# Attention halves skewed by one unit, softmax bias on GpSimd, first normalisation moved into the key and value part

### What is the reference?

```python
def attention(x, cond):                      # x: layernormed tokens
    q = fq_sym((x @ Wq + bq) / sqrt(32), axis=-1)      # per token and head
    k, v = split(cond @ Wkv + bkv)
    k = fq_sym(k, axis=-1)
    v = fq_sym(v, axis=2)                    # one scale per column
    attn = fq_unsigned(softmax(q @ k.T), axis=-1)      # round(p / (max/255)) * max/255
    return (attn @ v) @ Wp + bp

x = x + attention(layernorm(x), ctx)
x = x + experts(layernorm(x))                # top 4 of 32, and the shared one
```

### What was edited?

TensorE makes the first half of unit n and then the second half of unit n - 1; VectorE reduces them in that order. The bias moves from ScalarE to GpSimd, ahead of the cast in each unit, and the cast falls back by a unit (BEHIND 3, LAG 7). VectorE's scale of the queries moves to GpSimd, its factor is folded into the rounding operation. The residual is added on TensorE, by a product of the identity with xr, and ScalarE copies the sum out. The first normalisation of all 16 token tiles is made in the front part, in four buffers, stored to DRAM and read back a tile at a time. The fourth plane of the spread queries is zeroed once and no longer written.

```diff
-    LAG = 6
-    BEHIND = 2
-    OUT_AT = (9, 11, 13, 14)
+    LAG = 7
+    BEHIND = 3
+    OUT_AT = (9, 10, 11, 13, 14)
...
+        x_buf = (xt, xr, cut(D), vT8[:, DC - 1, :].bitcast(F32))
...
         def pe_finish(pe, t, stage, bank):
...
+            elif stage == 1:
+                pe.wait_ge(x_again, 16 * (t + 1))
+                nc.tensor.matmul(bank[:], ident[:], xr, start=True, stop=False)
+                nc.tensor.matmul(bank[:], ones3[:], bias3[:, 2 * D:3 * D], start=False, stop=False)
...
         def pe_step(pe, tt, l):
...
-                scores(0)
+                scores(0, n, p, h)
...
-            if there(t):
-                scores(1)
+            if within(n - 1):
+                scores(1, n - 1, p if h else 1 - p, (h - 1) % H)
...
         def act_step(act, tt, l):
...
+            if h == 13 and there(t - 1):
...
+                nc.scalar.activation(x1, psAV[1 - p][:], ACT.Copy).then_inc(x1_ready, 1)
             if there(t):
                 slot, use = l % NS, (PAIR // NS) * tt + l // NS
-                if h == 0:
-                    act.wait_ge(minus_ready, t + 1)
-                act.wait_ge(half_max[1], n + 1)
-                nc.scalar.activation(NB[:, slot:slot + 1], M[:, 2 * slot + 1:2 * slot + 2], ACT.Identity,
-                                         bias=ln255[:], scale=nsq[p][:, h:h + 1]).then_inc(bias_ready, 1)
...
         def dve_scale(dve, t):
...
-            nc.vector.tensor_scalar(sq[p], amax, QSCALE / 127.0, 1e-8, ALU.mult, ALU.max).then_inc(q_scale, 1)
...
         def dve_whole(dve, t, p):
...
-            nc.vector.tensor_scalar(rz2, rc, QSCALE, None, ALU.mult).then_inc(q_factor, 1)
...
-            nc.vector.tensor_tensor(hv(q8), hv(psP[:]), bc(rz2, HD), ALU.mult).then_inc(q8_ready, 1)
+            nc.vector.scalar_tensor_tensor(hv(q8), hv(psP[:]), QSCALE, bc(rc, HD), ALU.mult, ALU.mult).then_inc(q8_ready, 1)
...
         def dve_step(dve, tt, l):
...
-            if h == 15 and there(t - 1):
...
-                nc.vector.tensor_tensor(x1, psAV[1 - p][:], xr, ALU.add).then_inc(x1_ready, 1)
-            if h == 13:
-                dve_stats(dve, t + 2)
...
-            if there(t):
-                dve.wait_ge(scores_made[1], n + 1)
-                dve.wait_ge(half_max[0], n + 1)
-                nc.vector.tensor_scalar(S[slot][:, HALF:TK], psS[1][:], 1.0, M[:, 2 * slot:2 * slot + 1],
-                                            ALU.mult, ALU.max, accum_out=M[:, 2 * slot + 1:2 * slot + 2]).then_inc(half_max[1], 1)
+            if within(n - 1):
+                dve.wait_ge(scores_made[1], n)
+                dve.wait_ge(half_max[0], n)
+                nc.vector.tensor_scalar(S[before][:, HALF:TK], psS[1][:], 1.0, M[:, 2 * before:2 * before + 1],
+                                            ALU.mult, ALU.max,
+                                            accum_out=M[:, 2 * before + 1:2 * before + 2]).then_inc(half_max[1], 1)
...
+        def pool_scale(pool, t, p):
...
+            nc.gpsimd.tensor_scalar(sq[p], amax, QSCALE / 127.0, 1e-8, ALU.mult, ALU.max).then_inc(q_scale, 1)
...
+            nc.gpsimd.tensor_scalar(qst[:, :, 0:3, :], hv(q8).unsqueeze(2).to_broadcast([P, H, 3, HD]),
                                         1.0, 0.0, ALU.mult, ALU.add).then_inc(q_spread, 1)
...
         def pool_step(pool, tt, l):
...
+            if there(t):
+                slot = l % NS
...
+                pool.wait_ge(half_max[1], n + 1)
...
+                nc.gpsimd.tensor_scalar(NB[:, slot:slot + 1], M[:, 2 * slot + 1:2 * slot + 2],
+                                            nsq[p][:, h:h + 1], LN255, ALU.mult, ALU.add).then_inc(bias_ready, 1)
...
             def keys(g, prefetch):
...
+                    if due(i):
+                        store_normal(i - 1, (r - 1) % 4)
+                    sp.wait_ge(x_in, 16 * (i + 1))
+                    apart(sp, i + 1)
+                    if prefetch or r < 3:
+                        sp.dma_start(x_buf[(r + 1) % 4], rows(x, i + 1)).then_inc(x_in, 16)
...
                     nc.vector.tensor_tensor(hv(ks[r % 2]), hv(k8), bc(ksc, HD), ALU.mult).then_inc(k_ready, 1)
+                    dve_stats(dve, i, r)
                     dve.wait_ge(k_high, i + 1)
                     nc.vector.tensor_tensor(hv(kr), hv(ks[r % 2]), kst[r % 2][:, :, 0, :], ALU.subtract).then_inc(k_rest, 1)
+                    dve_mean(dve, 0, i)
```

More of the change, by code:

```diff
@@ L53, in attention_and_experts @@
     xn2_dram = nc.dram_tensor("xn2_dram", (T, D + E), F32, kind="Internal").ap()
+    xn_dram = nc.dram_tensor("xn_dram", (T, D), F32, kind="Internal").ap()
     with ExitStack() as es:
@@ L251, in attention_and_experts @@
         q_amax = sem("q_amax")
-        q_factor = sem("q_factor")
+        spread_zero = sem("spread_zero")
         q_recip = sem("q_recip")
@@ L298, in attention_and_experts @@
         xn_ready = sem("xn_ready")
+        xn_stored = sem("xn_stored")
+        xn_in = sem("xn_in")
         y_ready = sem("y_ready")
@@ L351, in there, with within @@
             return not isinstance(t, int) or 0 <= t < TT
+        def within(n):
+            return not isinstance(n, int) or 0 <= n < TT * H
         block = es.enter_context(nc.Block())
@@ L369, in pe_query @@
             if stage == 0:
-                pe.wait_ge(xn_ready, t + 1)
+                pe.wait_ge(xn_in, 16 * (t + 1))
                 if due(t - 3):
@@ L401, in pe_finish @@
                 last.then_inc(attn_tr, 1)
+            elif stage == 1:
+                pe.wait_ge(x_again, 16 * (t + 1))
+                nc.tensor.matmul(bank[:], ident[:], xr, start=True, stop=False)
+                nc.tensor.matmul(bank[:], ones3[:], bias3[:, 2 * D:3 * D], start=False, stop=False)
             else:
-                c = stage - 1
+                c = stage - 2
                 if c == 0:
                     pe.wait_ge(attn_ev, t + 1)
-                    nc.tensor.matmul(bank[:], ones3[:], bias3[:, 2 * D:3 * D], start=True, stop=False)
                 last = nc.tensor.matmul(bank[:], anT[:, c, :], wp_sb[:, c, :], start=False, stop=(c == DC - 1))
@@ L430, in pe_step, with scores @@
             t = 2 * tt + p
-            def scores(c):
-                if due(n):
-                    pe.wait_ge(half_max[c], n)
+            def scores(c, m, pm, hm):
+                if due(m):
+                    pe.wait_ge(half_max[c], m)
                 for k in range(HALF // D):
-                    last = nc.tensor.matmul(psS[c][:, k * D:(k + 1) * D], qT[p][:, h, :],
-                                            kT[:, h, c * HALF + k * D:c * HALF + (k + 1) * D],
+                    last = nc.tensor.matmul(psS[c][:, k * D:(k + 1) * D], qT[pm][:, hm, :],
+                                            kT[:, hm, c * HALF + k * D:c * HALF + (k + 1) * D],
                                             start=True, stop=True)
@@ L463, in pe_step @@
                 pe_finish(pe, t - 1, 1 + OUT_AT.index(h), psAV[1 - p])
-            if h == 10:
+            if h == 12:
                 pe_route(pe, t - 2, 0)
-            if h == 12:
+            if h == 14:
                 pe_route(pe, t - 2, 1)
@@ L471, in act_step @@
             t = 2 * tt + p
-            if h == 10 and there(t - 2):
+            if h == 11 and there(t - 2):
                 if due(t - 1):
@@ L475, in act_step @@
                 nc.scalar.activation(xn2T.rearrange("p c t -> p (c t)"), psT[:], ACT.Copy).then_inc(router_ev, 1)
-            if h == 2 and there(t + 1):
+            if h == 0 and there(t + 1):
                 act.wait_ge(query_tr, t + 2)
                 nc.scalar.activation(xnT.rearrange("p c t -> p (c t)"), psT[:], ACT.Copy).then_inc(query_ev, 1)
-            if h == 8 and there(t - 1):
+            if h == 7 and there(t - 1):
                 if due(t):
@@ L484, in act_step @@
                 nc.scalar.activation(anT.rearrange("p c t -> p (c t)"), psT[:], ACT.Copy).then_inc(attn_ev, 1)
+            if h == 13 and there(t - 1):
+                if due(t):
+                    act.wait_ge(attn_mm, t)
+                if due(16 * (t - 1)):
+                    act.wait_ge(x1_stored, 16 * (t - 1))
+                if due(t - 1):
+                    act.wait_ge(xn2_ready, t - 1)
+                nc.scalar.activation(x1, psAV[1 - p][:], ACT.Copy).then_inc(x1_ready, 1)
             if there(t):
                 slot, use = l % NS, (PAIR // NS) * tt + l // NS
-                if h == 0:
-                    act.wait_ge(minus_ready, t + 1)
-                act.wait_ge(half_max[1], n + 1)
-                nc.scalar.activation(NB[:, slot:slot + 1], M[:, 2 * slot + 1:2 * slot + 2], ACT.Identity,
-                                         bias=ln255[:], scale=nsq[p][:, h:h + 1]).then_inc(bias_ready, 1)
                 act.wait_ge(bias_ready, n + 1)
@@ L504, in dve_mean, with dve_stats, dve_scale @@
             nc.vector.bn_aggr(mv[k], bst[k]).then_inc(ln_ag[k], 1)
-        def dve_stats(dve, t):
-            if not there(t):
-                return
```

(122 more changed lines are left out.)

12 lines of the change are left out of this document (1 added, 11 removed).

### What did one profiled run look like?

How to read it: one execution, slowest core, us unless ns; L and a number is a source line. 1 busy time by engine, 2 the same in 40 slices (tenths; PEclk the granted TensorE clock), 3 DMA queues, 4 the chain that set the end, 5 groups by cost and what they waited for, 6 DMA issues and landing times.

```text
span 1584.3 us, 27888 instructions
## 1 busy us (share of the span) xinstructions
PE 1313.4 (83%) x7826; PEld 663.6 (42%) x7923; DVE 1043.8 (66%) x1943; ACT 852.0 (54%) x1183; POOL 822.9 (52%) x611
## 2 busy tenths in 40 slices
PE   7997777787778778778777748879999998989997
PEld 3443333344444444434443434434444444444443
DVE  6546799999999999999999926733333332323333
ACT  2223699888899889989888932112221121212221
POOL 1001577678877777877776720434443443434441
PEclk9999689888998999888999969999999999999999
DMA  8433467675666566566656546455777666665545
GB/s 228 83 76 60 74 120 127 108 126 113 132 132 121 117 124 126 120 131 131 122 117 112 119 141 231 141 212 117 192 190 230 148 166 189 152 190 126 91 65 158
DMA packets 383108, 216.26 MB, mean 137 GB/s; under 512 B 346007, under 2 KB 346135, under 8 KB 378786
## 3 DMA queue, kind: packets, MB, share of 16 engines
q1 hardware_dynamic: 365186, 177.36, 46.2%
q0 software_dynamic: 17872, 38.29, 13.5%
HBM read 103.42 MB, written 36.70 MB: 88 GB/s over the span
## 4 chain that ended last, share of the span: by engine, by line
PE 28%; DVE 26%; issue 22%; DMA 17%; ACT 3%; DVEq 1%; POOL 1%; POOLq 0%; SPq 0%; ACTq 0%
DVE mem L542 15%; DMA acc_dram<-mem 15%; PE psS L752 11%; PE psS L760 4%; DVE mem L572 3%; PE psS L436 3%; PE psS L1570 2%; PE psAV L407 2%; PE psT L1181 1%; PE psP L1551 1%; ACT mem L495 1%; PE psP L744 1%; DMA mem<-xn_dram,mem 1%; DMA mem<-xn_dram 1%; DVE mem L518 1%
## 5 line engine op out<-in xcount | busy, mean ns | idle before, releaser
L627 POOL TENSOR_SCALAR mem<-mem 128x2048 bf16<-128x2048 uint8 x256 | 485.4, 1901 | 179.2 <-DMA mem<-mem 147.8
L495 ACT ACTIVATE mem<-mem 128x2048 uint8<-128x2048 f32 x256 | 536.1, 2094 | 12.4
L436 PE MATMUL psS<-mem 128*128 128x512 bf16 x929 | 323.1, 425 | 177.7 <-DVE mem L572 126.4
L752 PE MATMUL psS<-mem 128*128 (+1 forms) x752 | 358.7, 620 | 0.1
L572 DVE TENSOR_SCALAR_CACHE_REDUCE mem<-psS,mem 128x1024 f32<-128x1024 f32 x256 | 328.1, 1282 | 23.9
L542 DVE TENSOR_SCALAR_CACHE_REDUCE mem<-psS 128x1024 f32<-128x1024 f32 x256 | 311.8, 1218 | 16.1 <-PE psS L436 15.8
L786 DVE TENSOR_SCALAR mem<-psS 128x512 f32<-128x512 f32 x94 | 65.2, 693 | 344.6 <-PE psS L752 344.6
L1151 POOL DMA_INDIRECT acc_dram<-mem x78 | 124.6, 1597 | 232.5 <-DMA acc_dram<-mem 195.1
L780 ACT ACTIVATE mem<-mem 128x256 f32<-128x256 f32 x94 | 39.3, 418 | 360.2 <-DVE mem L786 360.2
L436 PEld LDWEIGHTS psS<-mem 128*128 128x128 bf16 x1024 | 74.4, 103 | 313.5 <-DVE mem L542 147.5
L752 PEld LDWEIGHTS psS<-mem 128*128 128x128 f32 x752 | 140.5, 197 | 152.5 <-issue 149.8
(11 more groups left out here) (206 smaller groups left out, 1202.9 us busy)
## 6 DMA issues: line engine op xcount, KB each, us to landing
mem<-in_moe_w SPq DMA_DIRECT2D x33, 1536.0 KB, 8.2
mem<-in_x SPq DMA_DIRECT2D x32, 256.0 KB, 3.0
acc_dram<-mem SPq DMA_DIRECT2D x29, 256.0 KB, 2.3
mem<-mem SPq DMA_TRANSPOSE x288, 3.1
xn_dram<-mem SPq DMA_DIRECT2D x17, 256.0 KB, 2.1
mem<-in_ctx_in SPq DMA_DIRECT2D x16, 256.0 KB, 3.2
mem<-xn_dram SPq DMA_DIRECT2D x16, 256.0 KB, 5.0
mem<-acc_dram SPq DMA_DIRECT2D x16, 256.0 KB, 4.2
```

Of the source, the lines that this page charges most:

```text
L436: last = nc.tensor.matmul(psS[c][:, k * D:(k + 1) * D], qT[p][:, h, :], kT[:, h, c * HALF + k * D:c * HALF + (k + 1) * D], start=True, sto ...
L495: nc.scalar.activation(p8[slot], S[slot], ACT.Exp, bias=NB[:, slot:slot + 1], scale=sq[p][:, h:h + 1], accum_out=Z[p][:, h:h + 1]).then_in ...
L627: nc.gpsimd.tensor_scalar(pb[slot], pT[slot].bitcast(U8).rearrange("p (j q b) -> p j b q", b=2, q=P), 1.0, 0.0, ALU.mult, ALU.add).then_in ...
L752: last = nc.tensor.matmul(bankG[o], xT[o if xo is None else xo][:, c, :], w(c * 2 * I, 2 * I), start=(c == 0), stop=(c == DC - 1))
```

### How fast was the old version?

| what | value |
|---|---|
| time of three runs | 1584.44 us median, 1582.97 to 1584.78 |
| the profiled execution | 1586.03 us, its span 1584.3 us |
| busy, share of the span | PE 83%, VectorE 66%, ScalarE 54%, GpSimd 52% |
| exponential, ScalarE | 256 times, 2094 ns each |
| bias, ScalarE | 256 times, 382 ns each |
| cast of the probabilities, GpSimd | 256 times, 1901 ns each |
| second half's copy and maximum, VectorE | 256 times, 1282 ns each |
| first half's copy and maximum, VectorE | 256 times, 1218 ns each |
| statistics and mean for the first normalisation, VectorE | 689 and 174 ns |

### Did it help?

Run time went down by 3.8%.

| kernel | median | spread | ratio to before, 95% interval |
|---|---|---|---|
| before | 1584.61 us | 1582.97 to 1598.28 | |
| changed | 1527.24 us | 1524.77 to 1530.69 | 0.9616 [0.9576, 0.9656] |

A forecast was written before the change was run, and what follows sets the result against it. VectorE was taken to bound the attention, with GpSimd nearly equal after the change. From 1584.4 us, 53 us saved (3.3 us a tile) and 5.5 us added for end lag and front part gave 1537 us, range 1512 to 1566 us.

The forecast's parts named there:

- the pause between the two halves of a unit: Attention, VectorE: interleaving halves of different units removes about 0.15 us in each of 16 units, 2.4 us a tile.
- small work: Attention, VectorE: residual sum, query scale, scaling factor and first statistics with their mean taken away, 2.6 us a tile.
- The scale of the queries: Attention, VectorE: one piece of the small work taken away, counted at 0.762 us.
- GpSimd as a second bound: Attention: GpSimd, given the bias, takes some 41 us a tile against VectorE's 41.5, so a tile takes 43 to 43.5 us.
- both savings: Attention, VectorE: pause and small work together 5.0 us a tile, 80 us over all, if VectorE stayed the only bound.
- the move of the bias: Attention: ScalarE loses 0.38 us each unit; GpSimd gets the bias at about 0.27 us a unit.
- one more unit of lag at the end: End of the attention: one unit more of lag costs 2.5 us.
- The front part: Before the attention: first rows queue behind the weights, costing some 3 us, while statistics fall into pauses.
- GpSimd late for the ring of four: Attention: GpSimd waits for a transpose, bias and exponential come late, the ring closes; about 1610 us; slower given 0.09.

### Why was the prediction right, and where its terms were off?

The forecast was 1537 us in a range of 1512 to 1566 us; the kernel took 1527.2 us.

**The main cause.** The changed kernel is faster because VectorE, which the attention is bound by, does a tile (16 units, one a head) in 42.0 us instead of 46.7. Two things were taken from it, the pause between the two halves of a unit and small work, as the prediction said. With the skew alone undone, so that the two halves of a unit are made and reduced one after the other again (the query rounding and one copy moved by a head to suit), the kernel took 1563.7 us, 36 us more, and VectorE idled 21.5 us in 550 ahead of second halves, against 0.7 us. The prediction priced the pause at 0.15 us in each unit, 2.4 us a tile; measured are 0.21 us in a unit where no small work fills it, and 2.2 us a tile. It had compared the 1.36 us behind a first half with the 1.23 us behind a second half, which is the longer operation; an operation that needs no maximum starts 1.15 us after a first half. This step held.

**The small work.** It was counted at 2.6 us a tile. The kernel with all of the change but the skew did a tile in 44.2 us, 2.5 us less than before, and was 1.7% faster (ratio 0.9827), the longer front part included. So this sum held too; what the residual sum and the statistics give by themselves no run took apart. Its largest piece was misread in kind. The scale of the queries isn't 0.76 us of work but 0.175 us and a wait for a cast of GpSimd to end. With the skew the chance meeting became the rule: in the changed kernel with this one operation back on VectorE it lasted 1.58 us as the median and the whole took 1561.9 us, 35 us more. So the gains depend on what else is in place: 36 us for the skew and 35 us for the scale's move are each measured with the other present, and the whole change is worth 57 us. The skew with the earlier query transpose, on the kernel before and with the scale left on VectorE at 1.69 us, gave 20 us only (ratio 0.9876, 0.9803 to 0.9948).

**What the skew needs.** The prediction passed over the transpose of the queries, which the change issues ahead of the probabilities of head 10 and no longer behind those of head 11. Skewed without that, the kernel took 1606.3 us, slower than before, as TensorE waited 35.6 us in twelve tiles for it; with it 1570.2 us.

**GpSimd as a second bound.** This is the step of the prediction that failed: it took the sum of both savings, 5.0 us a tile, and cut it to 3.3 us, as "with both so close, one tile should take 43 to 43.5 us". Measured are 42.0 us and 4.7 us. GpSimd is busy for 500.5 of 550 us, and the exponential waits 51.1 us in 550 for its bias, but the ring of four buffers takes that up: VectorE waits 1.5 us for ScalarE. Where GpSimd's spread of the queries over their three planes was cut to one, 0.85 us a tile, the time stayed (1525.3 us, a tile 42.2 us). Where the bias went back to ScalarE it was 1533.7 us, not told apart from the change. So the move of the bias, which was to take 0.38 us a unit from ScalarE, has no gain that these runs show. The attention as a whole became 71.1 us shorter, where 53 less 2.5 us were forecast. The 2.5 us, for one more unit of lag at the end, didn't come either: from the last second half to the last router logits it was 27.8 us before and 28.4 us after.

**The front part.** It was priced at 3 us and grew by 8.7 us, and the experts took 2.2 us more; these errors partly offset the 20.6 us by which the attention was undervalued, so the forecast came nearer than its terms. The front part is read from the traces alone, no run took it apart. VectorE waits 2.04, 0.45, 0.61 and 0.61 us for rows that its statistics need, the first of them behind the weights as forecast. The rest wasn't foreseen. Behind those waits TensorE waited 4.23 us for ScalarE, where it had been 1.64, and its granted clock fell to 0.50, 1.2 of 2.4 GHz, from 37 to 43 us, where it had been 1.00: 16 of the value products took 9.62 us instead of 7.13. In the five traces with the new front part they took 9.39 to 9.82 us. And three times, 0.39 or 0.40 us instead of 0.17, a 128x16 tensor_scalar of VectorE lasted until a GpSimd normalisation ended, which the change put there.

In all five traces 16 of these products took 8.83 us once more, near 111 us. That isn't due to a longer wait alone: they came after waits of 1.96 to 2.45 us, while after 2.66 us they took 7.13, and in the kernel before with the skew alone they took 8.83 us twice after 1.92 us. What decides it is open. Waits (2.04 + 0.45 + 0.61 + 0.61 = 3.7 us), slower products (2.5 + 1.7 = 4.2 us) and longer tensor_scalars (0.7 us) sum to 8.6 us and partly hide each other, as 8.1 us are lost behind the first key tile. The other 0.7 us lie ahead of it, where kernels with the old front part differ by as much.

In the changed kernel, the timeline of VectorE, that of PE, and two windows with their columns as start and end, length, busy us of PE, PEld, VectorE, ScalarE and GpSimd, granted clock, DMA share, GB/s:

```profile
24.88 0.69 DVE L521 BATCH_NORM_STATS2 mem<-mem 128x6 f32<-128x512 f32 x1 [2.04 <-DMA mem<-in_x]
28.18 0.39 DVE L1496 TENSOR_SCALAR mem<-mem 128x16 f32<-128x16 f32 x1
```

```profile
38.54 9.62 PE L1598 MATMUL psS<-mem 128*128 128x512 f32 x16 [4.23 <-ACT mem L1459]
```

```profile
29.00:51.00 22.00, 16.94 (x40) 7.56 (x39) 10.63 (x19) 6.13 (x10) 3.83 (x8) 0.84 0.71 178
39.00:41.00 2.00, 2.00 (x3) 0.71 (x3) 0.82 (x2) 0.06 (x1) 0.63 (x1) 0.50 1.08 267
```

The statistics themselves do lie in pauses, as forecast: away from these waits a key tile keeps its 5.3 to 5.5 us.

**The other side.** The way to a slower kernel that was named, GpSimd late for the ring of four, didn't come about: the casts waited 1.4 us in 550 for transposes.

### What carries over to other kernels?

When a reduction's result feeds the very next operation of the same engine, put another unit's work between them: here 0.21 us in a unit became 36 us over 256 units. A shift of one unit moves every deadline that hangs on it, so follow each queue that waits for a late result, above all a transfer queue that is served in order. Look at the shortest, not the mean record of a small operation on the busiest engine: here 175 ns at least and 762 ns on average meant a wait for another engine, and moving that operation to the engine that causes the wait can be worth far more than its length, 35 us here for 16 operations.

### What did the runs show of the hardware?

- A 128x16 tensor_scalar of VectorE from SBUF to SBUF lasts 0.175 us with GpSimd idle and up to 1.85 us beside a GpSimd cast of 1.90 us; it ends when the cast does, within 0.04 us. Beside a GpSimd tensor_scalar of 0.76 us it lasted 0.40 us and ended with it too. The tensor_scalar that reads PSUM and writes an accumulator (1.22 and 1.28 us), the reciprocal (0.25 us) and the statistics (0.69 us) kept their lengths beside casts.
- An operation of VectorE that takes the accumulator output of the operation ahead of it (a 128x1024 reduction of 1.22 us) and waits for its semaphore starts 1.36 us after that one's start; one that takes another value starts after 1.15 us.
- TensorE's granted clock in the attention (300 to 850 us) went from 0.90 to 0.98 as its single waits became shorter, on average 0.68 and 0.48 us; in the kernel with the skew alone, where they were 0.87 us, it was 0.86. Their sum doesn't order the clocks: it was 124 us before and 117 us with the skew alone. Which of the two drives the other no run took apart.
